# The product of the weights' totals, moved behind the second pair of scores of batch 2

## The chip, the core and the metric

The kernel runs on one core of one Trainium2 chip (trn2), in one launch. The metric is the device time of the launch in microseconds (us). The core has TensorE for matrix products (PE in the profile, with PEld for its weight loads), VectorE (DVE), ScalarE (ACT), GpSimd (POOL) and SyncE (SP), which here only issues transfers. Matrix products land in PSUM, in banks of 512 float32 columns on 128 partitions.

## The reference

Sixteen batches of 100 rows of width 512 go through one gated attention over 361 context rows, and then through a gated feed-forward block with weights rounded to -1, 0 or 1. Cut to what matters:

```python
def weight_quant(w):
    s = 1.0 / jnp.clip(jnp.mean(jnp.abs(w)), EPS, None)
    return jnp.clip(jnp.round(w * s), -1.0, 1.0) / s

# attention: 16 query heads, 4 key and value heads, head width 32
Q, K, V = layernorm(x) @ Wq, ctx @ Wk, ctx @ Wv
scores = Q K / sqrt(32) + slope * (key - row)      # then the mask
x = x + tanh(g_xattn) * (softmax(scores) V) @ Wo
# feed-forward, activations rounded to 8 bits, weights to three values
h = silu(bit_linear(ln(x), w_gate)) * bit_linear(ln(x), w_up)
x = x + tanh(g_ffn) * bit_linear(rms_norm(h), w_down)
```

Each of the three weight matrices (512 x 2048) needs the mean of its absolute values before any of it can be rounded. The change is about the small computation that makes these three means.

## The kernel before

The order of work is written out by hand for each engine, and the engines wait for each other on semaphores.

**Stages.** First the queries of all batches are projected. Then the context of each batch is turned into keys and values (`ctx_step`, 16 of them), with the scores of batches 0 and 1 between the last ones. Then come batches 2 to 15 of the attention, and behind it the feed-forward in tiles of 128 rows.

**The attention pipeline.** For each batch `b` TensorE makes eight pairs of scores (`scores(b, u)`, line 1381) in the two PSUM pairs `wide[0]` and `wide[1]` in turn. VectorE takes the largest of each row of a pair (`largest_scores`, line 1040, counted by `s_maxed`), so a pair must wait until the pair before last has been read. After eight pairs VectorE splits the negated maxima into two parts (`split_max`, lines 1047 and 1049, tile `nm_q`, counted by `nm_split`), TensorE turns them (`turn_maxima`, line 1418), ScalarE copies them out (`nm_t`), and SyncE stores them as rows of the queries (line 405, `nm_in`). Only then can TensorE make the scores of that batch a second time, turned (`scores_t`, line 1395, twelve per batch in `bank[0]` and `bank[1]`); ScalarE exponentiates each (`exps`, line 741, `exp_done`), and TensorE multiplies them with the values into `bank[2]` (line 1407) and with ones into `bank[3]` for the sums (line 1410), both in `values_and_sums`, three times a batch. The table `BEHIND` fixes which of these steps of earlier batches follow each pair of scores; so behind pairs 0, 1, 2 and 3 of batch 2 stand, among others, the turned scores 4 of batch 0; 5, the turn of batch 1's maxima and 6; 7; and 8, the first `values_and_sums` of batch 0, and 9. Batch 0's turned scores 0 to 3 come before batch 2.

**The weights' means.** ScalarE has summed the absolute values of the weights per partition by the end of the context stage (`w_abs`). `weight_sums` (VectorE, line 1024) adds them to three columns. `weight_totals` (TensorE, line 1367) multiplies these with a matrix of ones, which gives every partition the three totals; before the change they go into columns 400 to 402 of one bank of `wide[1]`, which the scores leave free. `weight_scales` (VectorE, lines 1029 to 1036) makes the means, their reciprocals (`w_scale_set`) and three more small scalars. GpSimd waits for `w_scale_set` and then rounds the weights in 24 chunks (`quantise`, lines 545, 547 and 552); each chunk's place must be free of stored keys, and behind each the load of a later chunk is issued (line 540).

**The place before.** On TensorE the product stands ahead of all scores of batch 2 and waits for all maxima of batch 1; the second pair of batch 2 uses the bank that VectorE reads the totals from, so it waits for `w_scale_set`. On VectorE `weight_sums` and `weight_scales` stand between the split of batch 1 and the first maximum of batch 2.

Of the kernel before, what the change touches and what calls it, by code (L numbers as in the profile page):

```python
# [31 lines left out]
ALU = mybir.AluOpType  # L32
# [4 lines left out]
B, SQ, D = 16, 100, 512  # L37
# [8 lines left out]
F = 2048  # L46
# [8 lines left out]
PAIRS = H // 2  # L55
# [9 lines left out]
LN_EPS, Q_EPS, RMS_EPS = 1e-5, 1e-5, 1e-6  # L65
# [25 lines left out]
def flamingo_block(nc, x, ctx_t, mask, gates, wq, wk, wv, wo, w_ffn, ln_w, alibi_q, alibi_k, eye, out):  # L91
# [12 lines left out]
    def new(name, shape, dt):  # L104

        t = at(place[0], name, shape, dt)
        place[0] += size(shape, dt)
        return t
# [13 lines left out]
    ones_all = new("ones_all", [P, P], F32)  # L122
# [88 lines left out]
    def cols(n):  # L211
        used[0] += n
        assert used[0] <= small.shape[1]
        return small[:, used[0] - n:used[0]]
# [10 lines left out]
    w_sum, w_mean, w_scale = cols(3), cols(3), cols(3)  # L225
# [15 lines left out]
    with ctx:  # L241
        def psum(name, shape):
            return ctx.enter_context(nc.psum_tensor(name, shape, F32))

        def sem(name):
            return ctx.enter_context(nc.semaphore(name))

        bank = [psum(f"bank{i}", [P, 512]) for i in range(4)]
        wide = [psum(f"wide{i}", [P, 2, 512]) for i in range(2)]
# [29 lines left out]
        wstat = sem("wstat")  # L279
        w_total = sem("w_total")  # L280
        w_scale_set = sem("w_scale_set")
# [5 lines left out]
        k_done, v_done, v_ready = sem("k_done"), sem("v_done"), sem("v_ready")  # L287
# [4 lines left out]
        s_done, s_maxed = sem("s_done"), sem("s_maxed")  # L292
# [48 lines left out]
        def qk_count(b):  # L341

            return 96 * (b // SLOTS + 1)
# [590 lines left out]
        def _(dve):  # L934
# [86 lines left out]
            def weight_sums():  # L1021

                dve.wait_ge(abs_done, WCH)
                nc.vector.tensor_reduce(w_sum, w_abs.rearrange("p (m c) -> p m c", m=3), AX_X, ALU.add).then_inc(wstat, 1)

            def weight_scales():

                dve.wait_ge(w_total, 1)
                nc.vector.tensor_scalar(w_mean, wide[1][:, 1, 400:403], 1.0 / (D * F), Q_EPS, ALU.mult, ALU.max).then_inc(wstat, 1)
                dve.wait_ge(wstat, 2)  # L1030
                nc.vector.reciprocal(w_scale, w_mean).then_inc(w_scale_set, 1)

                nc.vector.tensor_scalar(w_g, w_mean[:, 0:1], 1.0 / 127.0, None, ALU.mult).then_inc(wstat, 1)
                nc.vector.tensor_scalar(w_u, w_mean[:, 1:2], 1.0 / 127.0, None, ALU.mult).then_inc(wstat, 1)
                dve.wait_ge(gate_done, 1)
                nc.vector.tensor_scalar(w_dg, w_mean[:, 2:3], gate_t[:, 1:2], 1.0 / 127.0, ALU.mult, ALU.mult).then_inc(wstat, 1)

            def largest_scores(b, u):
                dve.wait_ge(s_done, b * PAIRS + (u + 1))
                nc.vector.tensor_reduce(row_max[b % 2][:, 2 * u:2 * u + 2], wide[u % 2][0:SQ, :, 0:SK], AX_X, ALU.max).then_inc(s_maxed, 1)  # L1040

            def split_max(b):

                dve.wait_ge(s_maxed, b * PAIRS + PAIRS)
                if b > 0:
                    dve.wait_ge(nm_turned, b)
                nc.vector.tensor_scalar(nm_q[:, 0:H], row_max[b % 2][:, :], -1.0, None, ALU.mult).then_inc(nm_split, 1)
                dve.wait_ge(nm_split, b * 2 + 1)
                nc.vector.scalar_tensor_tensor(out=nm_q[:, H:2 * H], in0=row_max[b % 2][:, :], scalar=-1.0,
                                               in1=nm_q[:, 0:H].bitcast(F32), op0=ALU.mult, op1=ALU.subtract).then_inc(nm_split, 1)  # L1050

            def normalise(b, step):

                if step == 0:
                    dve.wait_ge(inv_ready, b + 1)
                    nc.vector.tensor_tensor(log_sum[:, :], sum_kept[:, :], inv_sum[:, :], ALU.mult).then_inc(newton_step, 1)
                elif step == 1:
                    dve.wait_ge(newton_step, b * 2 + 1)
                    nc.vector.scalar_tensor_tensor(out=log_sum[:, :], in0=log_sum[:, :], scalar=2.0, in1=inv_sum[:, :],
                                                   op0=ALU.subtract, op1=ALU.mult).then_inc(newton_step, 1)  # L1060
                else:
                    dve.wait_ge(newton_step, b * 2 + 2)
                    o = o_t[:, :, bass.ds(b * SQ, SQ)]
                    nc.vector.scalar_tensor_tensor(out=o, in0=o, scalar=-1.0, in1=log_sum[:, :].rearrange("p (h q) -> p h q", h=HPG),
                                                   op0=ALU.mult, op1=ALU.mult).then_inc(o_ready, 1)
# [18 lines left out]

            split_max(1)
            weight_sums()
            weight_scales()
            for b in range(2, B):
                for u in range(PAIRS):
                    largest_scores(b, u)  # L1090
                    if b >= 3:
                        for step in NORMALISE_BEHIND.get(u, ()):
                            normalise(b - 3, step)
                split_max(b)
                if b == 10:
                    dve.wait_ge(wo_high, 1)
                    nc.vector.tensor_tensor(wo_l[:, :, :], wo_f[:, :, :], wo_h[:, :, :].bitcast(F32), ALU.subtract).then_inc(wo_low, 1)
# [201 lines left out]
        def _(pe):  # L1299
# [63 lines left out]
            def weight_totals():  # L1363

                pe.wait_ge(wstat, 1)
                pe.wait_ge(s_maxed, 2 * PAIRS)
                nc.tensor.matmul(wide[1][:, 1, 400:403], ones_all[:, :], w_sum, start=True, stop=True).then_inc(w_total, 1)

            def scores(b, u):

                if u == 0:
                    pe.wait_ge(qk_in[b % SLOTS], qk_count(b))
                if b == 2 and u == 1:
                    pe.wait_ge(w_scale_set, 1)
                if b > 0 or u > 1:
                    pe.wait_ge(s_maxed, b * PAIRS + (u - 1))
                if b == 1 and u == 1:
                    pe.wait_ge(nm_ready, 1)
                for k in range(2):
                    g, h = divmod(2 * u + k, HPG)  # L1380
                    mm = nc.tensor.matmul(wide[u % 2][0:SQ, k, 0:SKP], qs[b % SLOTS][0:ROWS_S, g, h * SQ:(h + 1) * SQ],  # L1381
                                          ks[b % SLOTS][0:ROWS_S, g, :], start=True, stop=True)
                mm.then_inc(s_done, 1)
# [14 lines left out]
            def values_and_sums(b, kt):  # L1398

                n = KT_USED[kt]  # L1400
                pe.wait_ge(exp_done, b * UNITS + G * (kt + 1))
                if kt == 0:
                    pe.wait_ge(nm_ready, min(b + 2, B))
                    if b > 0:
                        pe.wait_ge(o_copied, b * 2)
                for g in range(G):
                    nc.tensor.matmul(bank[2][32 * g:32 * g + 32, 0:HQ], v_all[0:n, b, kt * P + DH * g:kt * P + DH * (g + 1)],  # L1407
                                     p_t[0:n, kt * G + g, :], start=(kt == 0), stop=(kt == 2), tile_position=(0, 32 * g))
                for g in range(G):
                    mm = nc.tensor.matmul(bank[3][32 * g:32 * g + 32, 0:HQ], ones_keys[0:n, :], p_t[0:n, kt * G + g, :],  # L1410
                                          start=(kt == 0), stop=(kt == 2), tile_position=(0, 32 * g))
                mm.then_inc(pv_done, 1)
# [7 lines left out]
            def behind(b, u):  # L1420

                for kind, old, n in BEHIND[u]:
                    if not 0 <= b - old < B:
                        continue
                    if kind == "t":
                        scores_t(b - old, n)
                    elif kind == "pv":
                        values_and_sums(b - old, n)
                    elif b > old:
                        turn_maxima(b - old)  # L1430
# [12 lines left out]
            for u in range(PAIRS):  # L1443
                if u > 0:
                    behind(1, u)
            weight_totals()
            for b in range(2, B):
                for u in range(PAIRS):
                    scores(b, u)
                    behind(b, u)  # L1450

            def attention_out(t, rows=P):
                pe.wait_ge(ol_ready, t + 1)
# [69 lines left out]
            scores_t(B - 1, 4)  # L1523
            scores_t(B - 1, 5)
            values_and_sums(B - 1, 0)
            scores_t(B - 1, 6)
            scores_t(B - 1, 7)
# [107 lines left out]
```

## Time and profile before

| | us |
|---|---|
| median of three runs | 522.7 |
| lowest and highest | 520.52, 523.39 |
| the profiled execution | 517.19 |
| its span, first to last instruction | 515.4 |
| TensorE busy in it | 464.3 (90%) |
| VectorE, ScalarE, GpSimd busy | 368.7, 327.3, 229.6 |

The profile comes from one execution of its own. All times in it count from the start of its span. Idle time of an engine is put down to the instruction that ended it, and the chain of waits follows the work that ended last back to the start. Busy times of TensorE are those of overlapping matmuls, so a busy TensorE isn't one at its peak. The granted clock is a share of the full 2.4 GHz.

### The profile page before, as it was taken

To read this page: it belongs to the slowest core of one execution; us is meant where nothing else is said; L and a number is where in the kernel's file an instruction comes from. 1 tells how busy PE (TensorE), PEld (TensorE's weight loads), DVE (VectorE), ACT (ScalarE), POOL (GpSimd) and SP (SyncE) were. 2 spreads that over 40 slices of the span, in tenths; PEclk is the share of its full clock that TensorE was granted. 3 is DMA by queue.
4 is the path that set the end of the run, shared out by engine and by line. 5 is a ranking of instruction groups with operands and counts; after the bars stand their busy time and mean duration, and the time that the engine had idled before them with its cause. 6 is when DMAs were issued, how large, how long until landed. Compare 5 with 4: busy or idle time off the path is not lost.

```text
span 515.4 us, 8038 instructions
## 1 busy us (share of the span) xinstructions
PE 464.3 (90%) x2710; PEld 295.7 (57%) x2710; DVE 368.7 (72%) x678; ACT 327.3 (64%) x580; POOL 229.6 (45%) x250
## 2 busy tenths in 40 slices
PE   0899978999989999998899998988999999999966
PEld 0889977889975555554445544444454545555522
DVE  4797554357767988988778884477777678777762
ACT  0466626776656666767556666677777777777760
POOL 1100000000147776856254771067777677777630
PEclk9999998999989999999889999999999999999988
DMA  7789888999948889998676812014433333333323
GB/s 199 187 287 381 300 300 301 252 379 306 255 104 184 207 204 227 209 222 187 133 165 145 215 43 104 0 32 112 95 92 93 73 90 90 85 90 92 73 51 71
DMA packets 62976, 85.48 MB, mean 166 GB/s; under 512 B 37378, under 2 KB 48850, under 8 KB 61278
## 3 DMA queue, kind: packets, MB, share of 16 engines
q1 hardware_dynamic: 57758, 59.87, 46.0%
q0 software_dynamic: 3456, 12.58, 8.8%
q10 hardware_dynamic: 1728, 12.58, 7.0%
q8 instruction: 19, 0.31, 0.2%
q14 instruction: 15, 0.12, 0.1%
HBM read 57.94 MB, written 9.85 MB: 132 GB/s over the span
## 4 chain that ended last, share of the span: by engine, by line
PE 53%; DVE 15%; ACT 14%; DMA 9%; issue 6%; SPq 2%; POOL 1%; ACTq 0%; DVEq 0%; POOLq 0%
PE bank L1306 13%; PE wide L1486 9%; PE bank L1407 6%; PE bank L1395 6%; PE wide L1381 6%; PE bank L1410 5%; PE bank L1496 5%; ACT p_t L741 3%; DMA qs<-nm_t 2%; DVE row_max L1040 2%; DMA ct<-ctx_t 2%; DMA abs_a<-w_ffn 2%; DMA mask_u<-mask 1%; DMA yq<-y_int 1%; ACT sq_junk L863 1%
## 5 line engine op out<-in xcount | busy, mean ns | idle before, releaser
L1040 DVE TENSOR_REDUCE row_max<-wide 100x2 f32<-100x722 f32 x128 | 110.1, 902 | 23.7 <-PE wide L1381 22.7
L741 ACT ACTIVATE p_t<-bank 121x400 f32<-121x400 f32 x192 | 91.4, 506 | 54.9 <-PE bank L1395 51.9
L1486 PE MATMUL wide<-w_q,xq 128*128 128x512 bf16 x384 | 86.9, 380 | 3.0 <-DVE h L1157 2.7
L586 POOL TENSOR_TENSOR z<-h,lnw 128x512 f32<-128x512 f32 x48 | 61.1, 1275 | 15.5 <-DVE h L1157 14.9
L1486 PEld LDWEIGHTS wide<-w_q,xq 128*128 128x128 bf16 x384 | 35.5, 98 | 51.9 <-DVE h L1157 8.2
L1395 PE MATMUL bank<-qs,ks 103*121 103x400 f32 x144 | 52.7, 396 | 7.0 <-ACT p_t L741 6.2
L540 POOL DMA_DIRECT2D quant_in<-w_ffn x24 | 14.3, 596 | 99.9 <-PE bank L1360 93.3
L1496 PE MATMUL bank<-w_q,yq 128*128 128x512 bf16 x192 | 46.4, 396 | 2.8 <-DMA yq<-y_int 2.7
L871 ACT ACTIVATE z<-z,small 128x1024 f32<-128x1024 f32 x24 | 29.6, 1235 | 29.4 <-DVE small L1191 29.4
L1395 PEld LDWEIGHTS bank<-qs,ks 103*121 103x121 f32 x144 | 25.8, 187 | 39.0 <-issue 16.3
L1381 PE MATMUL wide<-ks,qs 101*100 101x362 f32 x192 | 45.3, 340 | 0.6 <-ACT nm_t L645 0.4
L984 DVE TENSOR_TENSOR ctl<-ct,cth 128x1445 fp32r<-128x1445 f32 x16 | 26.6, 1664 | 26.4 <-ACT cth L645 26.2
L1157 DVE TENSOR_TENSOR h<-act,wide 128x512 f32<-128x512 f32 x50 | 34.2, 685 | 13.8 <-ACT act L853 13.5
L1407 PE MATMUL bank<-p_t,v_all 120*32 120x400 f32 (+1 forms) x384 | 43.5, 525 | 0.0
L1410 PE MATMUL bank<-p_t,ones_keys 120*32 120x400 f32 (+1 forms) x384 | 42.5, 515 | 0.0
L552 POOL TENSOR_SCALAR w_q<-quant_in 128x1024 bf16<-128x1024 f32 x24 | 29.7, 1237 | 28.5 <-DMA ks<-m_scratch 23.5
L853 ACT ACTIVATE act<-wide,small 128x512 f32<-128x512 f32 x50 | 33.7, 677 | 8.7 <-PE wide L1486 8.6
L545 POOL TENSOR_SCALAR quant_in<-quant_in,small 128x1024 f32<-128x1024 f32 x24 | 29.5, 1229 | 17.7 <-DMA quant_in<-w_ffn 15.6
L1496 PEld LDWEIGHTS bank<-w_q,yq 128*128 128x128 bf16 x192 | 19.0, 101 | 28.1 <-DMA yq<-y_int 5.4
L1381 PEld LDWEIGHTS wide<-ks,qs 101*100 101x100 f32 x192 | 31.1, 170 | 3.9 <-DVE row_max L1040 1.6
L1163 DVE TENSOR_REDUCE small<-z 128x1 f32<-128x1024 f32 x24 | 29.1, 1210 | 0.0
L547 POOL TENSOR_SCALAR quant_in<-quant_in 128x1024 f32<-128x1024 f32 x24 | 27.8, 1158 | 2.0
(169 smaller groups left out, 984.3 us busy)
## 6 DMA issues: line engine op xcount, KB each, us to landing
quant_in<-w_ffn POOLq DMA_DIRECT2D x24, 512.0 KB, 6.2
ct<-ctx_t SPq DMA_DIRECT2D x16, 722.0 KB, 9.0
abs_b<-w_ffn ACTq DMA_DIRECT2D x7, 1024.0 KB, 7.7
ks<-k_all SPq DMA_DIRECT2D x36, 181.0 KB
q_scratch<-qhl SPq DMA_DIRECT2D x16, 400.0 KB, 8.1
abs_a<-w_ffn ACTq DMA_DIRECT2D x5, 1024.0 KB, 8.4
qs<-q_scratch SPq DMA_DIRECT2D x12, 400.0 KB
xb<-x SPq DMA_DIRECT2D x12, 256.0 KB, 2.9
```

Of the source, the lines that this page charges most:

```text
L586: nc.gpsimd.tensor_tensor(z[par][0:rows, c], h[0:rows, c], lnw[0:rows, c], ALU.mult).then_inc(z_done, 1)
L741: nc.scalar.activation(p_t[:, j, :], bank[j % 2][0:KT, 0:HQ], ACT.Exp).then_inc(exp_done, 1)
L853: nc.scalar.activation(silu_g[j % 2][0:rows, :], wide[j % 2][0:rows, 0, :], ACT.Silu, scale=f_cg[par][0:rows]).then_inc(silu_done, 1)
L1040: nc.vector.tensor_reduce(row_max[b % 2][:, 2 * u:2 * u + 2], wide[u % 2][0:SQ, :, 0:SK], AX_X, ALU.max).then_inc(s_maxed, 1)
L1157: nc.vector.tensor_tensor(h[r, 512 * j:512 * j + 512], silu_g[j % 2][r, :], wide[j % 2][r, 1, :], ALU.mult).then_inc(h_done, 1)
L1306: mm = nc.tensor.matmul(dst, a, b, start=(n == 0), stop=(n == last))
L1381: mm = nc.tensor.matmul(wide[u % 2][0:SQ, k, 0:SKP], qs[b % SLOTS][0:ROWS_S, g, h * SQ:(h + 1) * SQ], ks[b % SLOTS][0:ROWS_S, g, :], start ...
L1395: nc.tensor.matmul(bank[j % 2][0:KT, 0:HQ], ks[b % SLOTS][:, g, KT_AT[kt]:KT_AT[kt] + KT], qs[b % SLOTS][:, g, :], start=True, stop=True). ...
L1407: nc.tensor.matmul(bank[2][32 * g:32 * g + 32, 0:HQ], v_all[0:n, b, kt * P + DH * g:kt * P + DH * (g + 1)], p_t[0:n, kt * G + g, :], start ...
L1410: mm = nc.tensor.matmul(bank[3][32 * g:32 * g + 32, 0:HQ], ones_keys[0:n, :], p_t[0:n, kt * G + g, :], start=(kt == 0), stop=(kt == 2), ti ...
L1486: mm = nc.tensor.matmul(wide[j % 2][0:rows, m, :], xq[par][:, c, 0:rows], w_q[:, m * C + c, 512 * j:512 * j + 512], start=(c == 0), stop=( ...
L1496: mm = nc.tensor.matmul(bank[1][0:rows, :], yq[:, k, 0:rows], w_q[:, 2 * C + k // 4, (k % 4) * D:(k % 4 + 1) * D], start=(k == 0), stop=(k ...
```

## The change

The product moves from ahead of batch 2 to behind the second pair of scores of batch 2 and the steps that follow that pair. It writes into columns 400 to 402 of `bank[3]`, the sums' bank, whose last user before is the context stage. Its wait for batch 1's maxima is replaced by one for the values of all batches having been read out of that bank. The second pair of scores no longer waits for the scales; the first `values_and_sums` of batch 0 does. On VectorE the scales move behind the second maximum of batch 2.

```diff
             def weight_scales():
                 dve.wait_ge(w_total, 1)
-                nc.vector.tensor_scalar(w_mean, wide[1][:, 1, 400:403], 1.0 / (D * F), Q_EPS, ALU.mult, ALU.max).then_inc(wstat, 1)
+                nc.vector.tensor_scalar(w_mean, bank[3][:, 400:403], 1.0 / (D * F), Q_EPS, ALU.mult, ALU.max).then_inc(wstat, 1)
...
             split_max(1)
             weight_sums()
-            weight_scales()
             for b in range(2, B):
                 for u in range(PAIRS):
                     largest_scores(b, u)
+                    if b == 2 and u == 1:
+                        weight_scales()
...
             def weight_totals():
                 pe.wait_ge(wstat, 1)
-                pe.wait_ge(s_maxed, 2 * PAIRS)
-                nc.tensor.matmul(wide[1][:, 1, 400:403], ones_all[:, :], w_sum, start=True, stop=True).then_inc(w_total, 1)
+                pe.wait_ge(v_ready, B)
+                nc.tensor.matmul(bank[3][:, 400:403], ones_all[:, :], w_sum, start=True, stop=True).then_inc(w_total, 1)
...
             def scores(b, u):
-                if b == 2 and u == 1:
-                    pe.wait_ge(w_scale_set, 1)
...
             def values_and_sums(b, kt):
                 if kt == 0:
                     pe.wait_ge(nm_ready, min(b + 2, B))
                     if b > 0:
                         pe.wait_ge(o_copied, b * 2)
+                    else:
+                        pe.wait_ge(w_scale_set, 1)
...
-            weight_totals()
             for b in range(2, B):
                 for u in range(PAIRS):
                     scores(b, u)
                     behind(b, u)
+                    if b == 2 and u == 1:
+                        weight_totals()
```

## Rows read from the trace of the kernel before

**Rows 1.** The page: shares of the chain that ended last, by engine.

```profile
PE 53%; DVE 15%; ACT 14%; DMA 9%; issue 6%; SPq 2%; POOL 1%; ACTq 0%; DVEq 0%; POOLq 0%
```

**Rows 2.** The chain of waits, 140 to 180 us: start, us, engine, output, line.

```profile
148.82 1.31 DVE nm_q L1047
...
150.33 0.09 DVE small L1024
...
154.87 0.82 PE bank L1407 x8
155.69 0.67 PE bank L1410 x8
```

**Rows 3.** Timeline, 141 to 176 us: start, us, engine, line, operation; idle before and releaser.

```profile
147.07 1.72 DVE L1040 TENSOR_REDUCE row_max<-wide 100x2 f32<-100x722 f32 x2
...
147.75 1.94 ACT L741 ACTIVATE p_t<-bank 121x400 f32<-121x400 f32 x4 [0.78 <-PE bank L1395]
...
148.31 0.84 PE L1395 MATMUL bank<-qs,ks 103*121 103x400 f32 x2 [0.41 <-ACT p_t L741]
...
148.70 1.39 POOL L533 CAST ks_late<-ks 7x1448 fp32r<-7x1448 f32 x1
...
150.46 0.39 PE L1367 MATMUL wide<-small,ones_all 128*128 128x3 f32 x2 [1.32 <-DVE small L1024]
...
150.88 0.16 DVE L1029 TENSOR_SCALAR small<-wide 128x3 f32<-128x3 f32 x1 [0.48 <-PE wide L1367]
...
151.08 0.18 DVE L1031 RECIPROCAL small<-small 128x3 f32<-128x3 f32 x1
...
151.39 1.72 DVE L1040 TENSOR_REDUCE row_max<-wide 100x2 f32<-100x722 f32 x2
151.43 1.12 POOL L545 TENSOR_SCALAR quant_in<-quant_in,small 128x1024 f32<-128x1024 f32 x1 [1.35 <-issue]
```

**Rows 4.** Stretches of one us: PE, PEld, DVE, ACT, POOL busy, clock, DMA, GB/s.

```profile
149.00:150.00 1.00, 0.14 (x1) 0.00 (x0) 1.00 (x1) 0.69 (x2) 1.00 (x1) 1.00 1.05 301
...
152.00:153.00 1.00, 1.00 (x5) 0.76 (x4) 1.00 (x2) 0.50 (x2) 0.92 (x2) 0.50 1.06 159
```

**Rows 5.** The line of the split's first half: ns, least, median and most.

```profile
L1047 DVE TENSOR_SCALAR nm_q<-row_max x16: 174/472/1508, 128.3 to 309.2; 100x16 fp32r<-100x16 f32 x16
```

**Rows 6.** Timeline of TensorE's matmuls in a steady stretch, at 162 us.

```profile
162.35 0.50 PE L1381 MATMUL wide<-ks_late,qs_late 101*100 101x362 f32 x2
162.69 0.35 PE L1395 MATMUL bank<-qs,ks 103*121 103x400 f32 x1
162.88 0.48 PE L1381 MATMUL wide<-ks_late,qs_late 101*100 101x362 f32 x2
```

**Rows 7.** Timeline of GpSimd, a wait at 222.81 us and its last chunk.

```profile
222.81 1.05 POOL L552 TENSOR_SCALAR w_q<-quant_in 128x1024 bf16<-128x1024 f32 x1 [2.56 <-DMA ks<-m_scratch]
...
303.25 1.37 POOL L552 TENSOR_SCALAR w_q<-quant_in 128x1024 bf16<-128x1024 f32 x1
```

**Rows 8.** The chain of waits again, 147 to 330 us, later pieces.

```profile
165.05 5.05 DMA qs<-nm_t
...
239.99 1.51 issue
...
243.54 1.41 PE bank L1407 x8
244.95 1.33 PE bank L1410 x8
...
311.71 2.74 PE wide L1306 x12
```

**Rows 9.** Stretches of two us, the one from 244 us.

```profile
244.00:246.00 2.00, 2.00 (x16) 0.43 (x8) 1.74 (x3) 0.69 (x2) 1.65 (x3) 0.50 0.05 12
```

**Rows 10.** The stored maxima: issue to landing in 140 to 235; TensorE's wait at 170.14.

```profile
DMA to landing us min/median/max: 2.4/4.3/5.5
...
170.14 0.63 PE L1395 MATMUL bank<-qs,ks 103*121 103x400 f32 x2 [0.34 <-DMA qs<-nm_t]
```

## Prediction

> **What bounds the kernel now.** I read the shares of the chain of waits first [rows 1]: TensorE carries 53% of the chain that ends last, VectorE 15%, ScalarE 14%, DMA 9%. TensorE is therefore the engine to follow, and an edit is worth the time by which its next matmul starts earlier. The second view is the chain through the place of the change [rows 2]. There it leaves TensorE: it runs through the first half of the split of batch 1's maxima on VectorE (148.82, 1.31 us), the second half, then the weights' sums (150.33) and only then back to TensorE; the first matmul on the values of batch 0 comes at 154.87. The third view is the timeline of all engines [rows 3]. TensorE finishes the scores of batch 0 turned (148.31 plus 0.84, so 149.15) and does nothing until the product at 150.46; the row puts 1.32 us of idle on the weights' sums. ScalarE has run out of scores to exponentiate as well: its four end at 149.69. The fourth view gives busy time and clock by stretch [rows 4]: TensorE is busy 0.14 of the microsecond from 149, and the clock granted from 152 to 153 is 0.50, the lower of the two levels (1.2 instead of 2.4 GHz). The stall thus costs twice: the idle time, and slow matmuls after it.
>
> Why does VectorE deliver the sums so late? The split's first half takes 1.30 us there and ends at 150.12, when GpSimd's copy does (148.70 plus 1.39, 150.09) [rows 3]. Elsewhere the same instruction takes as little as 174 ns, with a median of 472 and a maximum of 1508 [rows 5]. The change touches neither of these two instructions, so I leave them at their times.
>
> **The change, part by part.**
>
> *What TensorE no longer waits for.* Ahead of the scores of batch 2 stood the product, which waited for the sums (150.42) and for all maxima of batch 1. Without it the first pair of scores waits only for the maximum before last of batch 1: two end at 148.79 (147.07 plus 1.72), so the earlier by about 147.97. TensorE can go on as soon as the last turned scores are issued. I walk the new order with the gaps of a steady stretch [rows 6]: 0.34 us from a pair of scores to the next turned scores, 0.19 from those to the next pair. ScalarE's first four exponentials end at steps of 1.94/4 = 0.485 us: 148.24, 148.72, 149.20, 149.69.
> - First scores of batch 2: about 148.95. Turned scores 4 wait for the third exponential: 149.25. Second pair: 149.45. Turned scores 5 wait for the fourth: 149.75.
> - The turn of batch 1's maxima waits for the split's second half, which ends where the chain goes over to the sums, 150.33 [rows 2]: it starts at 150.4. Turned scores 6: 150.5. Then the moved product: it starts near 150.7 and occupies TensorE for at most its 0.39 [rows 3], before 151.1. Its own wait for the sums is over by then.
> - VectorE takes the first maximum of batch 2 at 150.45 instead of 151.39, since it need not wait for the product nor do the scales first. Two take 1.72, so the first is through at 151.35, the second at 152.17.
> - The third pair of scores (151.40) and the fourth (152.22) wait for these two. From the fourth pair 0.34 + 0.19 = 0.53 lead to the values: 152.75.
>
> Against 154.87 in the chain (its weight load and the matmul's row begin at about 154.80, which I take) this is **2.05 us earlier**. Part of it is the clock: with the full clock in both, the fourth pair of the kernel before would wait for the second maximum (151.39 plus 1.72, 153.11), the values would start at 153.16 + 0.53 = 153.69, and the gain would be 0.94. The other 1.11 is the slow stretch, which I take to be gone: the idle 1.3 us are now cut into pieces of some 0.3 us with scores between them.
>
> *What moves on VectorE.* The scales now stand between the second and third maximum: 151.39 - 150.88 = 0.51 us [rows 3]. They start at 152.17, and the product has been there for over 1 us, so their wait costs nothing. Behind them is the third maximum, from 152.7 to 153.6. TensorE asks for it at its fifth pair, after values (0.82) and sums (0.67) [rows 2], some 154.5. That cover of 0.9 us hides the 0.51; without it the 0.51 would all be paid.
>
> *The added wait.* The sums' bank holds the product, so the values of batch 0 now wait for the reciprocal. It ends 0.38 after the scales begin (151.08 + 0.18 - 150.88) [rows 3], at 152.55; the values want to start at 152.75. Cost nothing, with a cover of only 0.2. Queued behind this wait is all of TensorE; each tenth by which VectorE is later than I walk, past 0.2, is paid.
>
> *The queues.* GpSimd begins to quantise on the reciprocal: at 152.7 instead of 151.43, 1.3 us later, while the attention runs 2 us earlier. No instruction of GpSimd moves, but each of its weight loads, issued behind a chunk, does. GpSimd has room: at 222.81 it waits 2.56 us for the keys' load of a later batch, and its last chunk ends at 304.6 [rows 7], while TensorE asks for the last one only behind the projection of 311.71 [rows 8]. Cost nothing. On SP's queue the store of batch 1's maxima comes 2 us earlier, and with it the late mask row and the next loads of queries and keys; their order stays.
>
> **The sum** is 517.19 - 2.05 = 515.14 for the profiled execution (span 515.4). That execution lies 5.5 below the median of the three times, 522.7, and I carry the difference over as it is: **520.7**, or -0.4%. About 0.5% (2.6 us; the three times spread by 2.87) is what a measurement here can tell from no change.
>
> The Trainium skill bears on the clock. *TensorE: Matmul & The Clock Gate* (Part 1) has it that the reduced clock is the default which activity lifts, and that the chip looks at this activity in a rhythm that does not restart with the kernel. The fall after the stall agrees [rows 4]. By that rule a stall of this size need not bring the fall in every execution, and an execution without it has 0.94 to gain; this is the first rival, whose price stands on rows alone.
>
> **The rivals.**
>
> *The clock gives nothing.* Either timed executions of the kernel before had no slow stretch here (0.94 gained), or the new kernel keeps one from 151.3: then the third and fourth pair and the turned scores take about twice their gaps, the values start at 153.3, and run slow to about 154.9. Their pass with the sums ends near 155.6 instead of 156.3, 0.7 gained. For it: pieces of idle remain. Against it: the idle microsecond is filled. **521.8 to 522.0.**
>
> *Another fall goes as well.* Near 240 the chain has 1.51 us of waiting; the values and sums after it take 1.41 and 1.33 [rows 8] instead of 0.82 and 0.67 [rows 2], at a clock of 0.50 [rows 9]: 1.25 us, some 1.5 with the scores beside them at the same ratio. The new kernel comes there 2 us earlier, which can spare it that fall or leave it. 2.05 + 1.5 = 3.55: **519.1.**
>
> *The gain is swallowed by a transfer.* The chain passes through the DMA of batch 2's maxima (165.05, 5.05 us) [rows 8], and TensorE waits 0.34 for it at 170.14 [rows 10]. If this landing is set by the traffic around it and not by its issue, the 2 us become a longer wait there. For it: landings range from 2.4 to 5.5 us [rows 10]. Against it: the traffic it competes with moves earlier too, except GpSimd's loads. **522.7.**
>
> *Slower: GpSimd out of step.* Until its wait at 222.81 puts it back in step with the attention, GpSimd meets the splits of six batches (2 to 7) at other points of its chunk, 3.3 us displaced. A split that meets it badly takes 1508 ns instead of the median 472 [rows 5], 1.04 more, and TensorE's turn waits for it. Two such meetings more than now eat up the gain; four more give 4.1 - 2.05 = +2.1: **524.8.** For it: the 1.30 and 1.39 that end together [rows 3]. Against it: some of the six are badly met already, so fewer is as likely as more. *SBUF — State Buffer* of the Trainium skill (Who interferes with whom) calls the port pair that these two engines share an exclusive lock, which the split's form may take and a maximum never; this agrees with those two rows.
>
> **How the numbers follow.** Chances: forecast 0.45, clock gives nothing 0.22, another fall goes 0.17, swallowed 0.09, slower 0.07. The range runs from 519.1 less half the spread of the three times (1.4) to 522.7 plus as much: 517.7 to 524.1; it leaves out most of the slower case and the rare loss of both later falls. Faster by over 0.5% means under 520.1: most of the case in which another fall goes, and three tenths of the forecast, 0.28. Slower by over 0.5% (above 525.3): the far part of the slower case and chance, 0.06. Between them 0.66.
>
> **What the new profile would show.** The steps are right if the scores of batch 2 start near 149.0, the second maximum of batch 2 ends near 152.2, the values of batch 0 start at 152.7 to 152.9 relative to the same end of the last projection of the context, no idle time of theirs is put down to the reciprocal, and the clock stays at 1.00 from 151 to 155. They are wrong if the values wait on VectorE's scales, if the fifth or sixth pair waits for a maximum, or if the store of batch 2's maxima no longer goes out 2 us earlier. The forecast as a whole is wrong if the 2 us are there at 155 and gone at 223.

## The result, and the profile after

| | kernel before | changed kernel |
|---|---|---|
| median | 521.79 us | 518.12 us |
| lowest and highest | 518.0, 527.11 | 514.58, 525.0 |
| profiled execution, span | 517.19, 515.4 | 514.58, 512.6 |

The ratio is 0.9942, with a 95% interval of 0.9919 to 0.9965: 0.58% of 521.79, or 3.0 us, less (1.8 to 4.2). The forecast was 2.05 us less, 520.7 against 522.7. The time lies in its range and the gain's sign is right, but the gain is about one and a half times the forecast and just past the 0.5% that had 0.66 of the chance on the other side. The interval includes the 2.05. The ratio is taken from fast runs alone, and so does not equal that of the two medians, which lie 3.7 us apart.

The page of the changed kernel: its span and its shares of the chain, against [rows 1].

```profile
span 512.6 us, 8037 instructions
...
PE 51%; DVE 20%; ACT 13%; DMA 7%; issue 6%; SPq 2%; POOL 1%; ACTq 0%; POOLq 0%; DVEq 0%
```

VectorE has more of the chain than before (20% instead of 15%). To compare places, both traces need a common start, since the changed kernel's execution came out of the context stage 1.01 us later. I take the start of VectorE's last low keys of the context; it is 146.62 in the kernel before and 147.63 here. The timeline of the changed kernel through the place of the change answers to [rows 3]:

```profile
147.63 0.53 DVE L1019 TENSOR_TENSOR k_all<-bank,k_all 128x362 fp32r<-128x362 f32 x1 [2.80 <-ACT k_all L645]
...
149.83 1.30 DVE L1047 TENSOR_SCALAR nm_q<-row_max 100x16 fp32r<-100x16 f32 x1
150.00 0.49 PE L1380 MATMUL wide<-ks,qs 101*100 101x362 f32 x2
...
150.63 0.50 PE L1380 MATMUL wide<-ks,qs 101*100 101x362 f32 x2
...
151.33 1.72 DVE L1040 TENSOR_REDUCE row_max<-wide 100x2 f32<-100x722 f32 x2
...
151.70 0.28 PE L1368 MATMUL bank<-small,ones_all 128*128 128x3 f32 x2
...
152.97 0.15 DVE L1029 TENSOR_SCALAR small<-bank 128x3 f32<-128x3 f32 x1
...
153.15 0.18 DVE L1031 RECIPROCAL small<-small 128x3 f32<-128x3 f32 x1
...
153.47 1.72 DVE L1040 TENSOR_REDUCE row_max<-wide 100x2 f32<-100x722 f32 x2
...
153.79 0.88 PE L1408 MATMUL bank<-p_t,v_all 120*32 120x400 f32 x8
```

Both pairs of scores of batch 2 come before the split is over, the product lies behind them, and the first values start at 153.79, that is 6.16 after the common start. In the kernel before it is 154.80, or 8.18. The gain at this place is 2.02 us. The clock does not fall, in contrast to [rows 4] (stretches of one us; the last four numbers of a row are GpSimd's busy time, the granted clock, the DMA share and GB/s):

```profile
150.00:151.00 1.00, 1.00 (x7) 0.79 (x5) 1.00 (x1) 0.87 (x3) 1.00 (x1) 1.00 1.12 294
...
152.00:153.00 1.00, 0.71 (x3) 0.43 (x3) 1.00 (x3) 0.40 (x1) 0.00 (x0) 1.00 1.06 190
153.00:154.00 1.00, 0.94 (x8) 0.59 (x11) 0.97 (x7) 0.60 (x2) 0.49 (x1) 1.00 1.12 170
```

Further on the 2.02 is not simply carried. From the first values of batch 0 to those of batch 6 the kernel before takes 64.91 us (154.80 to 219.71) and the changed one 66.55 (153.79 to 220.34): 1.64 given back. The chain of the changed kernel shows by what. It goes through slow splits on VectorE in batch after batch; of the rows shown, the one at 216.58 is the split's second half, the others are first halves. Then, near 240, it has the same 1.5 us of waiting as before, but the values and sums behind it take 0.81 and 0.67 where [rows 8] has 1.41 and 1.33.

```profile
183.03 1.20 DVE nm_q L1047
...
193.94 1.52 DVE nm_q L1047
...
205.18 1.50 DVE nm_q L1047
...
216.58 1.39 DVE nm_q L1049
...
227.48 1.51 DVE nm_q L1047
...
240.43 1.50 issue
...
243.98 0.81 PE bank L1408 x8
244.79 0.67 PE bank L1411 x8
```

TensorE itself is idle a little less there, 1.77 us instead of 2.05, by its timelines of the kernel before and of the changed kernel:

```profile
242.06 0.45 PE L1395 MATMUL bank<-qs,ks 103*121 103x400 f32 x1 [2.05 <-ACT p_t L741]
```

```profile
242.50 0.45 PE L1394 MATMUL bank<-qs,ks 103*121 103x400 f32 x1 [1.77 <-ACT p_t L741]
```

So in this execution the rival *GpSimd out of step* took 1.6 us, and the rival *another fall goes as well* gave most of it back: from the first values of batch 8 to those of batch 9 the kernel before takes 13.71 us and the changed one 12.61, or 1.10 less. What of this belongs to the change, and what to one execution, is for the experiments.

### The profile page after: what moved, and what is told of

The parts are those of the page before. It is cut to its first block, busy times and chain, and to the rows that moved or that the text cites. A ratio compares the mean times of both kernels' runs of the same rounds, so it can differ in the third digit from the quotient of the medians.

```text
span 512.6 us, 8037 instructions
## 1 busy us (share of the span) xinstructions
PE 461.4 (90%) x2710; PEld 293.9 (57%) x2710; DVE 371.6 (72%) x678; ACT 327.3 (64%) x580; POOL 226.4 (44%) x250
## 4 chain that ended last, share of the span: by engine, by line
PE 51%; DVE 20%; ACT 13%; DMA 7%; issue 6%; SPq 2%; POOL 1%; ACTq 0%; POOLq 0%; DVEq 0%
PE bank L1307 12%; PE wide L1488 8%; PE bank L1408 5%; PE wide L1380 5%; PE bank L1394 5%; PE bank L1411 5%; PE bank L1498 4%; DVE row_max L1040 4%; PE wide L1334 3%; ACT p_t L741 2%; DMA qs<-nm_t 2%; DMA mask_u<-mask 2%; DMA ct<-ctx_t 2%; ACT act L853 2%; ACT sq_junk L863 2%
## 5 line engine op out<-in xcount | busy, mean ns | idle before, releaser
L1498 PE MATMUL bank<-w_q,yq 128*128 128x512 bf16 x192 | 44.9, 388 | 2.2 <-DMA yq<-y_int 2.2
L1411 PE MATMUL bank<-p_t,ones_keys 120*32 120x400 f32 (+1 forms) x384 | 41.3, 502 | 0.0
L552 POOL TENSOR_SCALAR w_q<-quant_in 128x1024 bf16<-128x1024 f32 x24 | 26.5, 1106 | 24.8 <-DMA ks<-m_scratch 20.9
L545 POOL TENSOR_SCALAR quant_in<-quant_in,small 128x1024 f32<-128x1024 f32 x24 | 27.1, 1128 | 22.2 <-DMA quant_in<-w_ffn 19.1
L547 POOL TENSOR_SCALAR quant_in<-quant_in 128x1024 f32<-128x1024 f32 x24 | 30.4, 1269 | 2.0
```

The lines of the kernel that those rows point to most:

```text
L1498: mm = nc.tensor.matmul(bank[1][0:rows, :], yq[:, k, 0:rows], w_q[:, 2 * C + k // 4, (k % 4) * D:(k % 4 + 1) * D], start=(k == 0), stop=(k ...
```

## The experiments

The theory: (1) the 2 us at the place come from TensorE's stall and from the slow clock behind it, both ended by moving the product; (2) everything after that is carried, apart from GpSimd's meetings with the splits. The rivals: the gain is all idle time, or comes from the scales' place; the loss behind it comes from the stored maxima's transfer.

All places below are counted as above, and each row is one profiled execution. *Values* is the start of the first values of batch 0 after VectorE's last low keys; *0 to 6* is the time from there to the first values of batch 6; *waits* is all that TensorE waited for stored maxima up to 340 us.

| kernel | values | 0 to 6 | waits | span |
|---|---|---|---|---|
| before | 8.18 | 64.91 | 1.36 | 515.4 |
| before, another execution | 8.80 | 71.06 | 7.01 | 523.2 |
| before, stall filled | 7.25 | 67.61 | 4.03 | 519.7 |
| before, GpSimd held back | 7.73 | 66.06 | 3.50 | 518.9 |
| changed | 6.16 | 66.55 | 0.98 | 512.6 |
| changed, another execution | 6.18 | 64.88 | 1.09 | 513.1 |
| changed, copies behind the split | 5.37 | 65.21 | 1.05 | 513.5 |
| changed, scales one maximum later | 6.67 | 66.61 | 1.42 | 515.7 |
| changed, chunks in pairs | 6.18 | 66.63 | 1.66 | 512.9 |
| changed, one chunk per batch | 6.18 | 63.35 | 0 | 519.2 |
| changed, no chunk loads | 6.17 | 63.73 | 0 | 511.8 |
| product back ahead | 7.90 | 68.08 | 3.59 | 523.9 |
| scales back ahead | 7.98 | 75.34 | 7.94 | 524.6 |

### The stall filled

```diff
+            pe.wait_ge(v_ready, B)
+            for _ in range(8):
+                nc.tensor.matmul(bank[3][0:KT, 0:HQ], ks[0][:, 0, 0:KT], qs[0][:, 0, :], start=True, stop=True)
             weight_totals()
```

> The kernel before, with eight matmuls of no use put into TensorE's stall ahead of the product (they write the free sums' bank); every wait stays where it was. It takes the two costs of the stall apart. Counted from the start of VectorE's last low keys of the context, the first values of batch 0 start 8.18 us later in the kernel before and 6.16 in the changed one. Theory (the fall of the clock was 1.1 of the 2.0 us): no slow stretch behind the stall, values at about 7.1. Rival (the clock has no part, the idle wait is all): values at 8.2 whether TensorE was busy or not. A third possibility, that the clock falls here all the same, would show as 0.50 in the granted clock.

The first values start at 7.25, and the clock stays at its full level. TensorE's timeline (the line of the useless matmuls, the product, the values), and two stretches:

```profile
151.64 1.62 PE L1448 MATMUL bank<-qs,ks 103*121 103x400 f32 x8
153.13 0.38 PE L1367 MATMUL wide<-small,ones_all 128*128 128x3 f32 x2
...
156.52 0.88 PE L1407 MATMUL bank<-p_t,v_all 120*32 120x400 f32 x8
```

```profile
153.00:154.00 1.00, 1.00 (x8) 0.68 (x6) 0.49 (x6) 0.00 (x0) 0.00 (x0) 1.00 0.82 190
154.00:155.00 1.00, 1.00 (x6) 0.67 (x5) 1.00 (x4) 0.74 (x2) 0.90 (x1) 1.00 1.12 185
```

In this variant of the kernel before, work of no use made the stretch 0.93 us shorter (8.18 - 7.25), with no wait taken away. That is the clock's share in these executions; 1.11 was forecast. The other 7.25 - 6.16 = 1.09 is the wait itself; 0.94 was forecast. The rival without a clock is out: in all four executions that leave this stall unfilled (two of the kernel before, the one with GpSimd held back and the one with the product back ahead) the granted clock falls to 0.50 behind it.

### Both kernels in another execution

> The kernel before, unchanged, looked at once more. It tells what of the difference between the two traces belongs to the kernels and what to one execution. Counted from VectorE's last low keys of the context, the first values of batch 0 should start at 8.18 us again if the clock falls behind the stall, and at about 7.2 if it doesn't (as it didn't with the stall filled). From the first values of batch 0 to those of batch 6 it took 64.91 us: within 0.3 of that if the splits' meetings with GpSimd repeat, anywhere from 63.5 to 67 if they are chance.

> The changed kernel, unchanged, looked at once more, for the same reason. First values of batch 0 at 6.16 us after VectorE's last low keys in every execution (no part of it hangs on the clock, on our theory). From there to the first values of batch 6: 66.55 us again if GpSimd's place against the splits is set by the kernel, 63.5 to 67 if it is chance.

In the changed kernel the values start at 6.18, as in every variant that leaves this place alone (6.16 to 6.18). In the kernel before they start at 8.80 this time. Its stretches of one us tell why: the clock is at 0.50 already where the stall ends, and still at 156.

```profile
150.00:151.00 1.00, 0.09 (x1) 0.00 (x0) 1.00 (x1) 0.63 (x2) 1.00 (x1) 0.76 0.95 294
151.00:152.00 1.00, 0.59 (x3) 0.59 (x4) 0.32 (x3) 0.00 (x0) 0.04 (x1) 0.50 0.99 220
...
156.00:157.00 1.00, 1.00 (x6) 0.20 (x8) 0.97 (x2) 0.55 (x2) 0.70 (x2) 0.50 0.10 21
```

So the price of the stall changes from execution to execution, 2.0 and 2.6 us against the changed kernel. Counted at the first values it is even too small here, since the slow stretch runs on behind them. From there to the first values of batch 1 it takes 10.55 to 10.57 us in the kernel before and the changed one at the full clock, and 11.03 in this execution; counted at batch 1 the price is 2.0 and 3.1. The kernel before with GpSimd held back (below) has the same stall, and pays 1.6 at the first values and 2.4 at batch 1's. The Trainium skill (*TensorE: Matmul & The Clock Gate*, Part 1) has the chip look at activity in a rhythm that does not restart with the kernel; that the same stall was followed by a slow stretch of another place and length agrees with it.

Even without these 0.5 us the stretch 0 to 6 does not repeat: 64.91 and 71.06 before, 66.55 and 64.88 after. In the longer one of the kernel before, the chain runs through the stored maxima of batch 2, which took 6.66 us instead of 5.05 [rows 8]. TensorE then waited 1.94 for them, by its own timeline, instead of 0.34 [rows 10], and its clock fell there too (the values behind it 1.49 instead of 0.81):

```profile
167.07 6.66 DMA qs<-nm_t
...
175.83 1.49 PE bank L1407 x8
```

```profile
173.77 0.63 PE L1395 MATMUL bank<-qs,ks 103*121 103x400 f32 x2 [1.94 <-DMA qs<-nm_t]
```

### One part undone at a time

```diff
+            weight_totals()
             for b in range(2, B):
                 for u in range(PAIRS):
                     scores(b, u)
                     behind(b, u)
-                    if b == 2 and u == 1:
-                        weight_totals()
```

> The changed kernel with one part undone: the product stands ahead of all scores of batch 2 again, while the scales, the bank and the added wait stay as changed. Theory (the gain lies in TensorE not waiting for the sums): the stall is back, the first scores of batch 2 start some 4.1 us after VectorE's last low keys instead of 2.4, and the first values at 7.0 with the full clock, or near 8 if the clock falls behind the stall. Rival (the gain lies in the scales standing behind the second maximum and in the second pair's freedom): values stay at 6.2.

TensorE's timeline of this variant (the product, the first scores of batch 2, the first values of batch 0):

```profile
150.58 0.39 PE L1368 MATMUL bank<-small,ones_all 128*128 128x3 f32 x2 [1.31 <-DVE small L1024]
...
150.82 0.55 PE L1380 MATMUL wide<-ks,qs 101*100 101x362 f32 x2
...
154.64 1.08 PE L1408 MATMUL bank<-p_t,v_all 120*32 120x400 f32 x8
```

The wait for the sums is back, 1.31 us ahead of the product, the first scores start at 4.08 (150.82 - 146.74), the clock falls (0.50 from 152 to 154), and the values come at 7.90. With the scales and the waits as changed, 1.7 of the 2 us are gone: the rival of the scales' place is out as a cause by itself.

```diff
             weight_sums()
+            weight_scales()
             for b in range(2, B):
                 for u in range(PAIRS):
                     largest_scores(b, u)
-                    if b == 2 and u == 1:
-                        weight_scales()
```

> The changed kernel with the other part undone: the scales stand ahead of batch 2's first maximum on VectorE again, while the product stays behind the second pair. VectorE then waits for a product that comes two pairs later. Theory: the first maximum starts at about 5.0 us after VectorE's last low keys instead of 3.7 (the product's end plus 0.51 for the scales), the first values at about 7.2 instead of 6.16; TensorE idles for over a microsecond before its third pair, so a fall of the clock can add to it. Rival (the first maxima are not on the path there): values stay at 6.2.

VectorE's first maximum of batch 2 in this variant, then TensorE's third pair of scores, each from its timeline (in brackets the wait ahead of it and what ended it):

```profile
151.92 1.72 DVE L1040 TENSOR_REDUCE row_max<-wide 100x2 f32<-100x722 f32 x2
```

```profile
152.87 0.92 PE L1379 MATMUL wide<-ks,qs 101*100 101x362 f32 x2 [1.50 <-DVE row_max L1040]
```

The first maximum starts at 4.90 instead of 3.70 (151.33 - 147.63); TensorE waits 1.50 for its third pair and goes on at the lower clock (0.50 from 154 to 158), to 7.98. Neither half of the change gains more than 0.3 us at the first values alone, against the 8.18 of the kernel before; the product moved without the scales is the same wait at another place.

### The cover of the added wait

```diff
-                    if b == 2 and u == 1:
+                    if b == 2 and u == 2:
                         weight_scales()
```

> The changed kernel, with the scales one maximum later on VectorE (behind the third of batch 2). It measures the cover of the added wait, which was put at 0.2 us. Theory: the reciprocal ends some 0.9 later, so the first values wait for it and start 0.7 later, at about 6.9 us after VectorE's last low keys instead of 6.16, the idle time put down to the reciprocal. Rival (the wait for the scales is covered by more than that, as TensorE is late for another reason): values stay at 6.2.

VectorE's reciprocal and TensorE's first values, from the timelines of this variant:

```profile
154.62 0.18 DVE L1031 RECIPROCAL small<-small 128x3 f32<-128x3 f32 x1
```

```profile
154.94 0.88 PE L1408 MATMUL bank<-p_t,v_all 120*32 120x400 f32 x8 [0.43 <-DVE small L1031]
```

The reciprocal ends 0.83 later than in the changed kernel (6.53 against 5.70), the values 0.51. The cover was thus about 0.3 us, not 0.2. Past it the values wait for the reciprocal, as the bracket says, so what VectorE is late beyond it is paid.

### GpSimd's copies behind the split

```diff
                 pool.wait_ge(kl_ready, B)
+                pool.wait_ge(nm_split, 4)
                 nc.gpsimd.tensor_copy(qs_late[96:101, :, :], qs[0][96:101, :, :]).then_inc(late_set, 1)
```

> The changed kernel, with GpSimd's two copies of constant rows held back until the split of batch 1's maxima is done; nothing else moves. Theory (the split is blocked by the copy beside it): the split's first half takes 0.17 us instead of 1.30, the turn, the first maximum of batch 2 and with them the fourth pair of scores come 1.0 us earlier, values at about 5.2 us after VectorE's last low keys instead of 6.16; some 517 for the median if nothing gives it back. Rival (the split is slow there for a reason of its own, or ScalarE's exponentials bind the stretch as well): the first half stays at 1.3, or values stay at 6.0 to 6.2.

VectorE's timeline of this variant, the first half of the split of batch 1's maxima and the first maximum of batch 2:

```profile
148.66 0.17 DVE L1048 TENSOR_SCALAR nm_q<-row_max 100x16 fp32r<-100x16 f32 x1
...
149.36 1.73 DVE L1041 TENSOR_REDUCE row_max<-wide 100x2 f32<-100x722 f32 x2 [0.23 <-PE wide L1381]
```

The split's first half falls from 1.30 to 0.17. The first maximum starts at 2.90 instead of 3.70, and the values at 5.37 instead of 6.16: 0.79 gained of the 1.0 expected, since the first maximum now waits 0.23 for TensorE's first pair. This agrees with the exclusive lock of which *SBUF — State Buffer* in the Trainium skill (Who interferes with whom) tells. The time, 518.38 us with a ratio of 0.9939 (0.9907 to 0.9971) to the kernel before, cannot be told from the changed kernel's.

### GpSimd and the stretch behind

```diff
                 buf = quant_in[n % 2][:, :]
+                if n % 2 == 0:
+                    pool.wait_ge(nm_split, n + 4)
                 pool.wait_ge(quant_loaded[n % 2], (n // 2 + 1) * 16)
```

> The changed kernel, with GpSimd's rounding kept in step with the attention: each two chunks wait for the next batch's split (chunks 0 and 1 for batch 1's, 2 and 3 for batch 2's, and so on). GpSimd's work is the same. Theory (between batches 1 and 7 the changed kernel gives back 1.6 us because splits meet GpSimd's instructions): the first halves of the splits of batches 2 to 8 take 0.2 instead of up to 1.5 us, the first values of batch 6 start some 3 to 4 us earlier, counted from the first values of batch 0, than the 66.55 of the changed kernel (before: 64.91), and the whole is 3 to 5 us faster than the changed kernel. Rival (the loss between batches 1 and 7 is the stored maxima's landing or the order of the maxima): splits get short, but the values of batch 6 stay at 65 to 66.5 and the time stays within 1 us.

This did not do what it was meant to: 519.26 us, ratio 0.9941 (0.9902 to 0.998), splits of 1.5 us in most batches, the stretch at 66.63. The chunk pairs were late for another reason, their loads, so the added wait was over when they came to it. GpSimd's timeline of this variant, and from VectorE's a split that meets it:

```profile
163.68 1.11 POOL L547 TENSOR_SCALAR quant_in<-quant_in,small 128x1024 f32<-128x1024 f32 x1 [2.94 <-DMA quant_in<-w_ffn]
...
192.24 0.58 POOL L540 DMA_DIRECT2D quant_in<-w_ffn  x1 [0.30 <-POOL w_q L554]
192.87 1.13 POOL L547 TENSOR_SCALAR quant_in<-quant_in,small 128x1024 f32<-128x1024 f32 x1
```

```profile
192.53 1.51 DVE L1049 TENSOR_SCALAR nm_q<-row_max 100x16 fp32r<-100x16 f32 x1
```

The split starts at 192.53, during the issue of a load, and ends at 194.04, as the instruction behind that load does (194.00): by these times it waited for both.

```diff
                 buf = quant_in[n % 2][:, :]
+                if 1 <= n <= 7:
+                    pool.wait_ge(nm_split, 2 * n + 4)
```

> The changed kernel, with GpSimd's chunks 1 to 7 each held back until a split is done (chunk n for batch n+1's), one chunk per batch, so that GpSimd has finished when the next split comes. GpSimd falls behind by this, and the end of the kernel waits for it (up to some 20 us longer in all); the stretch up to batch 7 is what counts. Theory (splits that meet GpSimd cost the changed kernel its 1.6 us): the first halves of the splits of batches 2 to 8 take 0.17 us, and from the first values of batch 0 to those of batch 6 it takes 63.4 us (six times the 10.56 between batches 10 and 11, where no split was met) instead of 66.55. Rival (the landing of the stored maxima or the order of maxima sets this pace): splits at 0.17, the stretch at 65 to 66.5.

GpSimd falls behind by this, and the whole span is 519.2 us. The stretch took 63.35 us, to 0.05 of what was expected, and the splits of batches 2 to 8 took 0.17 or 0.18. But the loads had moved away from the stores as well: the stored maxima (issue to landing, 150 to 230) came in 2.6 us in the median, with no wait of TensorE; the row of the view of transfers:

```profile
DMA to landing us min/median/max: 1.9/2.6/4.9
```

The next run was to tell the two apart:

```diff
-                pool.wait_ge(quant_loaded[n % 2], (n // 2 + 1) * 16)
+                pool.wait_ge(quant_loaded[n % 2], 16)
...
                 if n + 2 < QN:
                     pool.wait_ge(quant_done, n + 1)
-                    load_quant(n + 2)
```

> The changed kernel without GpSimd's loads of weight chunks after the first two: each chunk rounds what lies in its buffer, so most of the weights are wrong, and GpSimd never waits for a load. GpSimd's instructions stay, its traffic goes. It takes apart the two ways in which GpSimd can cost the stretch from batch 0's first values to batch 6's (66.55 and 64.88 us in two looks, 63.35 with GpSimd kept clear of the splits). If the splits that meet GpSimd cost it: splits still take up to 1.5 us, the stored maxima land in under 3 us in the median instead of 4.3, and the stretch stays above 64.5. If the loads cost it, by holding up the landing of the stored maxima: the stretch falls to 63.4 although splits are met.

The stretch is 63.73. Two rows of this variant, the one of the split's line (count, then the least, median and largest ns) and the one of the stores':

```profile
L1046 DVE TENSOR_SCALAR nm_q<-row_max x16: 174/175/1308, 128.9 to 306.8; 100x16 fp32r<-100x16 f32 x16
```

```profile
DMA to landing us min/median/max: 1.9/2.8/5.0
```

Against the condition under which it was to decide, the splits were met far less too (median 175 ns; from batch 2 to 7 one of the halves took 0.67 and one 0.99, the others under 0.5). So this pair of runs leaves the two ways unseparated. What it does show is their sum: GpSimd's rounding costs the changed kernel 1.5 to 3.2 us between batches 0 and 6 (64.88 and 66.55 against 63.35).

The traces of the unaltered changed kernel separate them in part. From the first values of one batch to those of the next it takes 10.55 to 10.57 us where nothing interferes. Two pieces lie on the chain of the other execution:

```profile
163.10 5.32 DMA qs<-nm_t
...
192.52 1.51 DVE nm_q L1047
```

The batch with the first of them took 11.27 us (TensorE waits 0.60 for the store), the one with the second 11.22. So one late store and one slow split cost about the same there, some 0.7 us. In the profiled execution the chain runs through a store's landing in one batch of the stretch (11.24), and through a half of a split that takes 1.2 to 1.5 us in the next four (11.23, 11.24, 11.20 and 11.09; the first of the four has a wait of 0.24 for a store as well). Of its 3.2 us over 63.35 the splits thus have some 2.3 to 2.5, and the stores the rest.

```diff
             pool.wait_ge(w_scale_set, 1)
+            pool.wait_ge(exp_done, 8)
             for n in range(QN):
```

> The kernel before, with the start of GpSimd's rounding held back by some 3 us (until eight exponentials of batch 0 are done), so that GpSimd stands against the attention as it does in the changed kernel; nothing else is moved. Theory (the change itself, by shifting GpSimd 3.1 us against the attention, brought the worse meetings): the first halves grow to 1.2 to 1.5 us in batches 4 to 8 and the stretch from batch 0's values to batch 6's takes about 66.5 us instead of 64.9. Rival (which splits are met is chance of the execution, or the loss has another cause): the stretch stays at 64.9, or the look at the unchanged kernel spreads as widely.

In the kernel before, with GpSimd displaced as in the changed one, the stretch took 66.06, but the first halves of batches 4 to 8 took 0.65, 0.79, 0.52, 0.29 and 0.17, not 1.2 to 1.5; TensorE waited 3.50 for stored maxima instead. The other execution of the changed kernel has another pattern as well (0.98, 1.50, 0.55, 0.67, 0.44). The theory that the change itself brought the worse meetings has no support in these runs.

## Why the prediction was right or wrong

- *The wait that goes, and the order walked out.* Right. First maximum at 3.83 after the common start by the walk, 3.70 measured; second maximum's end 5.55 and 5.42; values 6.13 and 6.16. That one part alone gains little is no part of the forecast; the two runs show it.
- *The clock.* The mechanism was right: the stall brings the fall, and filling it ends the fall. The split was mis-sized: 0.94 for the wait and 1.11 for the clock, against 1.09 and 0.93. And 2.05 was the price in one execution. Counted at batch 1's first values the same stall cost 3.1 in another, and 2.4 in the variant with GpSimd held back, so the price there was more, and not less, as the rival *the clock gives nothing* had it.
- *The scales and the added wait.* Cost nothing, as said; the cover is about 0.3 instead of 0.2. The third maximum's 0.9 us of cover held: no pair behind waits for it.
- *The queues: "GpSimd has room", and its part put at nothing.* This step failed. It considered whether GpSimd would finish in time, which it did, and left its meetings with the splits to a rival of 0.07. These meetings and its loads beside the stored maxima cost the changed kernel 1.5 to 3.2 us in the stretch, and the stretch of the kernel before took 64.91 and 71.06 in its two executions. As the sum compared one execution with one, it needed this to be equal on both sides, and it isn't even equal to itself. That the change makes it worse or better no run shows.
- *The rival "another fall goes".* It happened in the profiled execution, near 240. It is not a property of the change: in the other execution TensorE idles 2.05 us there again, and the changed kernel's clock falls at 241, as the rows from 240 show. Nor does the idle time alone settle it: with the copies behind the split it is 1.76, and the clock falls all the same.

```profile
240.00:242.00 2.00, 2.00 (x19) 1.11 (x21) 1.55 (x2) 1.95 (x6) 0.10 (x1) 0.88 0.84 221
242.00:244.00 2.00, 2.00 (x14) 0.66 (x7) 1.94 (x3) 0.25 (x1) 1.70 (x2) 0.50 0.04 13
```

- *The rival "slower".* The mechanism exists: a half of a split takes up to some 1.3 us longer. From batch 2 to 7 one of the halves took 0.9 us or more in five splits of the changed kernel's profiled execution, and in two of the kernel before's. These three more left the stretch 1.64 us longer, which is some 0.55 each and not the rival's 1.04.
- *The rival "swallowed by a transfer".* It did not happen here: the store of batch 2's maxima went out 2.0 us earlier after the common start and landed 1.9 earlier (5.23 us instead of 5.05 on the way), and TensorE waited 0.51 for it instead of 0.34.
- *The whole.* The prediction's own sign of being wrong, the 2 us there at 155 and gone at 223, nearly came true in the profiled execution. Counted from the common start, the changed kernel leads there by 2.02 us at batch 0's first values, 0.38 at batch 6's, 2.59 at batch 15's and 3.81 at the end, and it reached the common start 1.01 late. That the two spans differ by 2.8, close to the forecast, is therefore in good part luck. In its other execution the changed kernel still leads the same trace of the kernel before by 2.03 at batch 6's first values. What is shown is 2.0 to 3.1 us at the place (counted at batch 1), which fits the measured 1.8 to 4.2. Whether the 3.0 has other parts is open; what made the last 1.22 us, behind batch 15's first values, no experiment asked. A candidate is the wait for stored maxima: 1.4 to 7.0 us in the four executions of the kernel before and its two variants, 1.0 to 1.7 in the five of the changed kernel and those of its variants that keep the gain at the place and the loads. These sums point that way, but no run tested why they differ.

## What to carry to other kernels

Where an engine is made to wait in its own program order for a small result that is needed much later, move the product behind work that is ready, and move its reader on the other engine along; one without the other gained at most 0.3 us here. Price a stall of TensorE as idle time plus the slow stretch behind it, and expect the second part to vary between executions. Before calling a background engine free, ask not only whether it finishes in time but what it holds up while it works: here short instructions on VectorE and short stores.

## What was not expected of the hardware

In the kernel before's other execution the stores of the maxima, 6 KB each, landed in 1.9 to 6.7 us (those issued from 150 to 230). With GpSimd's 512 KB loads held back or left out the median was 2.6 and 2.8; in the changed kernel it is 4.3:

```profile
DMA to landing us min/median/max: 3.6/4.3/5.2
```

A split of 174 ns took up to 1.5 us beside GpSimd, more than either of GpSimd's instructions there (0.58 and 1.13), and it ended when the instruction behind a load's issue did; with GpSimd kept clear of it it took 0.17 or 0.18.
